# GpSimd multiplies the tables of tiles by the token numbers in half A's routing, in both FFN blocks

**Profile.** One profiled execution on the slowest core, in us unless ns is written; L12 is line 12 of the kernel. 1 busy time (PEld: TensorE's weight loads), 2 busy tenths in 40 slices (PEclk: granted clock), 3 DMA queues, 4 the chain that ended last, 5 costly groups with the idle time before them and its releaser, 6 DMA issues.

```text
span 792.5 us, 17931 instructions
## 1 busy us (share of the span) xinstructions
PE 647.5 (82%) x5502; PEld 526.9 (66%) x5503; DVE 519.1 (66%) x1407; ACT 404.9 (51%) x962; POOL 399.3 (50%) x466
## 2 busy tenths in 40 slices
PE   2728999998679999999999999987827999998200
PEld 1518999997446777777777777764616999998100
DVE  7888644443667888888888887763788344457332
ACT  1634676764216555555555555545812677776000
POOL 4124566664625554555555522224016777777574
PEclk9858999998879999999999999999957999999655
DMA  8793455666554443444444433300603567685654
GB/s 265 245 310 98 132 174 172 165 173 126 145 156 128 121 120 112 122 120 123 122 117 127 114 110 89 101 23 3 213 16 104 176 190 189 167 202 170 212 154 122
DMA packets 94160, 113.48 MB, mean 143 GB/s; under 512 B 11648, under 2 KB 84624, under 8 KB 94096
## 3 DMA queue, kind: packets, MB, share of 16 engines
q1 hardware_dynamic: 80240, 74.87, 29.8%
q0 software_dynamic: 13824, 37.77, 19.6%
q10 hardware_dynamic: 32, 0.02, 0.0%
HBM read 49.30 MB, written 33.55 MB: 105 GB/s over the span
## 4 chain that ended last, share of the span: by engine, by line
PE 64%; DVE 13%; POOL 7%; issue 5%; DMA 5%; ACT 3%; SPq 1%; DVEq 0%; POOLq 0%; ACTq 0%
PE bank L872 14%; PE bank L879 7%; PE bank L479 6%; PE bank L420 6%; PE bank L440 5%; POOL shared L711 5%; PE bank L465 5%; PE bank L427 4%; PE bank L863 4%; PE bank L499 3%; PE bank L443 3%; PE bank L487 2%; DMA shared<-grouped_out,slot 1%; POOL gathered_rows L346 1%; DVE stats L1058 1%
## 5 line engine op out<-in xcount | busy, mean ns | idle before, releaser
L700 POOL DMA_INDIRECT spare<-normed,source x128 | 124.2, 970 | 122.1 <-PE bank L863 57.1
L872 PE MATMUL bank<-xeT,shared 128*128 128x128 f32 x1280 | 174.7, 281 | 0.3
L872 PEld LDWEIGHTS bank<-xeT,shared 128*128 128x128 f32 x1280 | 161.1, 197 | 1.1 <-issue 1.0
L370 POOL TENSOR_SCALAR_AFFINE_SELECT pr<-pr 128x512 f32<-128x512 f32 x128 | 81.1, 657 | 156.9 <-ACT pr L537 156.8
L590 DVE TENSOR_REDUCE mx<-bank 128x2 f32<-128x512 f32 (+1 forms) x192 | 128.3, 687 | 29.8 <-PE bank L443 28.1
L1138 DVE TENSOR_TENSOR hid<-bank,silu 128x128 f32<-128x128 f32 x160 | 46.6, 291 | 120.1 <-ACT silu L992 118.1
L537 ACT ACTIVATE pr<-bank 128x512 f32<-128x512 f32 x192 | 102.8, 608 | 32.1 <-PE bank L465 19.6
L1002 ACT COPY shared<-wgu_sb 128x512 f32 x160 | 97.6, 611 | 25.3 <-DVE eid L1159 16.1
L879 PE MATMUL bank<-wd_sb,hid 128*128 x320 | 99.0, 391 | 7.2 <-DVE hid L1138 6.9
L992 ACT ACTIVATE silu<-bank 128x128 f32<-128x128 f32 x160 | 44.4, 278 | 75.0 <-PE bank L872 74.4
L988 ACT COPY xeT<-bank 128x256 f32<-128x256 f32 x160 | 59.9, 374 | 35.6 <-PE bank L863 28.9
(11 more groups left out here) (175 smaller groups left out, 1054.9 us busy)
## 6 DMA issues: line engine op xcount, KB each, us to landing
grouped_out<-shared SPq DMA_DIRECT2D x160, 128.0 KB
shared<-parts SPq DMA_DIRECT2D x154, 128.0 KB
spare<-parts SPq DMA_DIRECT2D x70, 128.0 KB
normed<-shared SPq DMA_DIRECT2D x16, 512.0 KB, 3.5
wgu_sb<-_L_ffn_gate_up_proj_dram SPq DMA_DIRECT2D x8, 512.0 KB, 8.8
out_dram<-x_sb SPq DMA_DIRECT2D x16, 256.0 KB, 2.8
x_sb<-in_L_attn_x_dram SPq DMA_DIRECT2D x3, 1024.0 KB, 10.1
wd_sb<-in_L_ffn_down_proj_dram SPq DMA_DIRECT2D x4, 512.0 KB, 8.9
```

The lines of the kernel that those rows point to most:

```text
L700: nc.gpsimd.indirect_dma_start(xe[f][r], None, normed, bass.IndirectOffsetOnAxis(source[:, j:j + 1], 0)).then_inc(arrival(f, r), 16)
L872: last = nc.tensor.matmul(bank[2 + u][:, h * P:(h + 1) * P], wgu_tile[u][:, c, h * I:(h + 1) * I], xeT[:, u, c, :], start=(c == 0), stop=( ...
```

**Starting point.**

| what | value |
|---|---|
| time, median of 3 runs | 791.02 us (789.52 to 791.3) |
| profiled execution: its own time / its span | 794.26 us / 792.5 us |
| mean granted TensorE clock | 0.908 of full speed |
| PE busy | 647.5 us (82%) |
| DVE (VectorE) busy | 519.1 us (66%) |
| ACT (ScalarE) busy | 404.9 us (51%) |
| POOL (GpSimd) busy | 399.3 us (50%) |

**Task.**

```python
def ffn(h):                                   # 16 experts, the two best of each token
    x = h.reshape(-1, 256)
    p = sigmoid(x @ gate_w.T); p = p / p.sum(-1, keepdims=True)
    w, idx = top_k(p, 2);      w = w / w.sum(-1, keepdims=True)
    combine = (one_hot(idx, 16) * w[..., None]).sum(1)
    gate, up = split(einsum('th,ehf->etf', x, gate_up_proj), 2)
    y = einsum('eti,eih->eth', silu(gate) * up, down_proj)
    return einsum('eth,te->th', y, combine)
x = x + 0.5 * ffn(layernorm(x))
x = x + attention(layernorm(x))               # 16 heads of 16, causal, f32
x = x + 0.5 * ffn(layernorm(x))
```

**Change tried.** In half A (turns 0 to 3, `turns` is 4) the multiplication of `is_tile` by the token numbers is issued by GpSimd, in both FFN blocks; half B (turns 4 to 7) keeps it on VectorE. GpSimd waits for both comparisons of the turn, multiplies, and gives TensorE its `onehot_ready`. Operands, sizes and buffers are the same.

```diff
@@ ffn_pool, ahead of the fetches @@
+            for k in range(EARLY * TOPK // PLACES):
+                pool.wait_ge(s["match_ready"], 2 * k + 2)
+                tokens = token_h[:, :, :].rearrange("p t k -> p (t k)")[:, k * PLACES:(k + 1) * PLACES]
+                nc.gpsimd.tensor_tensor(is_tile[k % 2][:, 0:DONE, :], is_tile[k % 2][:, 0:DONE, :],
+                                        tokens.unsqueeze(1).broadcast_to([P, DONE, PLACES]), ALU.mult).then_inc(s["onehot_ready"], 1)
             pool.wait_ge(s["source_ready"], 1)
@@ one_hots(k), on VectorE @@
                     .then_inc(s["match_ready"], 1)
-                dve.wait_ge(s["match_ready"], 2 * k + 2)
-                nc.vector.tensor_tensor(is_tile[i][:, 0:n, :], is_tile[i][:, 0:n, :],
-                                        flat(token_h)[:, rs].unsqueeze(1).broadcast_to([P, n, PLACES]), ALU.mult)\
-                    .then_inc(s["onehot_ready"], 1)
+                if k >= turns:
+                    dve.wait_ge(s["match_ready"], 2 * k + 2)
+                    nc.vector.tensor_tensor(is_tile[i][:, 0:n, :], is_tile[i][:, 0:n, :],
+                                            flat(token_h)[:, rs].unsqueeze(1).broadcast_to([P, n, PLACES]), ALU.mult)\
+                        .then_inc(s["onehot_ready"], 1)
```

**Effect.** Change in run time: +0.42%.

The changed kernel takes 794.42 us as a median, against 790.63 us for the kernel before in the same series of 42 runs each. The ratio is 1.0042, with a 95% interval of 1.0029 to 1.0056: 3.3 us slower (0.0042 x 790.63), between 2.3 and 4.4 us. One run of the changed kernel fell into the chip's slower state (847.73 us, at a mean granted clock of 0.803) and is left out of the ratio. The ratio is estimated from all the other runs and not from the two medians, which lie 3.8 us apart, also within the interval.

The account below looks back on a forecast made before the run. VectorE was taken to set the pace in half A; a 1.1 us GpSimd multiplication in the buffer chain ends the matmuls 1.3 us later a block, 2.6 us in all: 793.6 us, in 8 of 10 cases 791.6 to 796.2.

Parts of the forecast that it names:

- Which engine sets the pace, and that a delay is passed on: Half A: VectorE sets the pace; busy 18.16 of the next 20.40 us, it passes delay to the expert tiles.
- What is removed: Half A on VectorE: four multiplications of 0.36 us go, worth 1.27 - 0.97 = 0.30 us a turn.
- The chain of one buffer: Half A: comparisons (0.97 us), GpSimd's multiplication, matmuls (0.94), then comparisons two turns on; two rounds plus one turn's lag.
- 51.3 + 2M: End of half A's last matmuls in us, first block; M is GpSimd's multiplication time, forecast 1.1 us, giving 53.55.
- The price of the multiplication: GpSimd in half A: 0.53 us for one operand, 0.9 with two, plus 0.2 beside VectorE, 1.1 us.
- the first term: GpSimd's two-operand multiplication in half A, from doubling the one-operand slope: 0.9 us.
- the added 0.2 us: Added to GpSimd's multiplication in half A for VectorE working on the same memory: 0.2 us.
- The step that was mis-sized: the conflict: Half A: VectorE working on the same memory lengthens GpSimd's multiplication by 0.2 us.
- The way to the other side: Half A: GpSimd multiplies in VectorE's 0.36 us, chain ends 0.2 us earlier a block, 790.5 us; faster by over 0.2%: 5%.
- the break-even of 0.48 us: Half A: the GpSimd multiplication time at which the change neither gains nor loses, 0.48 us.

Follow-up runs that it names:

- no_overlap: The changed kernel, with each turn's first comparison in half A waiting for GpSimd's multiplication of the turn before; 796.4 us, ratio 1.0080.

**Why the prediction was right, and which term was off.**

**The main cause.** The change is 3.3 us slower (ratio 1.0042, 1.0029 to 1.0056) because half A's routing takes 7.95 instead of 6.18 us in the first block and 7.93 instead of 6.18 us in the second. Two things do it. GpSimd's multiplication takes 0.825 us undisturbed where VectorE's took 0.36 us; and where it meets a comparison of parts on VectorE, one of the two takes longer, 1.40 for 0.825 us or 1.31 for 0.68 us, so most of the work taken off VectorE doesn't run beside it. The conflict is the larger part. On the path through the stage of the changed kernel the first multiplication is 0.57 us longer than undisturbed (1.40 us) and the last comparison of parts 0.63 us longer (1.31 us), 1.2 us of the 1.75 us. In the kernel before, with an operation of the same shape that nobody needs added on GpSimd, the stage grew by 1.89 us by itself; in the changed kernel with four buffers instead of two, where VectorE waits for no matmuls, it was still 1.21 us above before; only 0.54 us came back. And with the two engines kept from overlapping at all, every multiplication took 0.825 us and no comparison was long, so the extra lengths come from the overlap.

**Which engine sets the pace, and that a delay is passed on.** The prediction said that a delay in half A passes on to the end, since VectorE is nearly full behind it (busy for 18.17 of 20.41 us, before and after). Right: from the first write of `source` to the same matmuls of half B it is 20.41 us before and 20.38 us after, and from the first write of `source` in the second block to the end it is 203.83 and 203.94 us. The stages' 3.5 us are the timed 3.3 us within its interval.

**What is removed.** The forecast took 0.30 us a turn off VectorE, 1.27 - 0.97. Too little: 0.97 us is the time from the start of the first comparison to the end of the second, which the chain needs, but the next turn's comparison starts before that end. In the changed kernel a turn begins 0.88 us after the one before it where nothing disturbs it (46.11 to 46.99), so 0.39 us a turn are removed. The forecast's end time did not use the 0.30 us, and the error costs it nothing.

**The chain of one buffer.** Comparisons, GpSimd's multiplication M, matmuls, and only then the comparisons two turns on: this was the forecast's mechanism, with the last matmuls ending at 51.3 + 2M. It is there, as 1.72 us in which VectorE waits for the matmuls ahead of the third turn. With the undisturbed M of 0.825 us the formula gives an end at 52.95 us instead of 52.24 us, so an estimated 0.7 us a block of the added 1.75 us; the rest is put down to the conflict, about 1.1 us, near the 1.2 us of longer operations on the path. When the wait was taken away with four buffers only 0.54 us came back, because VectorE's operations then met GpSimd's instead.

**The price of the multiplication.** From GpSimd's one-operand passes the forecast worked out 0.9 us, and added 0.2 us for VectorE beside it, 1.1 us in all, and with it an end at 53.55 us (its own formula gives 53.5). Undisturbed it is 0.825 us, and 0.976 us on average in the changed kernel. So the first term was slightly too large, by 0.08 us: `no_overlap` shows 825 to 826 ns for all eight multiplications. That a second operand doubles the slope was the author's estimate, and no run shows this multiplication's slope, since it has 128x384 in all of them. In place of the added 0.2 us the changed kernel shows 0.15 us on average, nearly all of it in the first multiplication of each block, which is 0.57 us longer.

**The step that was mis-sized: the conflict.** The forecast saw that VectorE works on the same memory and charged 0.2 us to the multiplication, which stands twice in the chain: 0.4 us a block. Measured, it is 1.2 us a block on the path, because it lengthens the operations of both engines: the first multiplication of a block takes 1.40 us, 0.57 us more, and the comparison of parts in the last turn takes 1.31 instead of 0.68 us, 0.63 us more. That VectorE's own operations would grow was not in the sum at all. The added 1.75 us a block against 1.3 us forecast is this term, partly offset by the too high price of the multiplication, 0.9 for 0.825 us, also twice in the chain. The sum gave 2.6 us more, and the measured difference is 3.3 us. That the forecast of 793.6 us lies only 0.8 us from the measured 794.42 us is in part luck: these two errors work against each other.

Which of the two operations takes longer doesn't follow from the starts that the trace of after records: with VectorE's record 0.02 us behind the multiplication's the multiplication grew (1.40 us), with 0.11 us the comparison did (1.31 us). Nor does the whole length of the other one count: of the 0.825 us in GpSimd's record only 0.63 us hold VectorE up.

**The way to the other side.** It needed a multiplication as fast as VectorE's 0.36 us. It took 0.825 us, over the break-even of 0.48 us that the forecast worked out, and a fast one might have met the conflict too, which no run shows.

**What to carry to other kernels.**

An elementwise operation moved from VectorE to GpSimd saved VectorE 0.39 us a turn here, and each time it met a comparison and VectorE was the one held up, VectorE lost 0.63 of the 0.825 us that GpSimd's operation takes. So don't count on such operations of the two engines running side by side for free: put a loss of this kind into the sum, and look in the trace for instructions of one kind with two different lengths. Ask first whether the operation that moves lies between the busy engine and the next one in line; here it does, so its length and two handovers (0.16 us to GpSimd and 0.05 us to TensorE on the path of the changed kernel, first turn) are new between the comparisons and the matmuls, and two more buffers gave back only 0.54 of 1.75 us. An operation of the same shape, added on the second engine where nobody waits for it, prices the conflict by itself: here 1.89 us a block for four of them. No run here examined operations of VectorE with one operand beside GpSimd's, so whether those are held up too stays open.

**What the runs showed of the hardware that was not expected.**

- GpSimd's 128x384 two-operand operation is recorded at 0.825 us, but holds VectorE's up for only 0.63 us: a comparison of tiles took 0.98 instead of 0.35 us, one of parts 1.31 instead of 0.68 us, and a turn 1.90 instead of 1.27 us. The other 0.2 us cost VectorE nothing.
- Which operation took longer changed with less than 0.1 us of difference between the recorded starts. With a multiplication's record at 47.24 us and a comparison's at 47.26 us the comparison kept its 0.68 us and the multiplication took 1.40 us; with 50.69 and 50.80 us it was the other way round.
- GpSimd's first fetch starts 1.10 us behind the first write of `source` in the kernel before (52.26 to 53.36 us) and 0.47 us behind it in the changed one (54.06 to 54.53 us). With the operations that nobody waits for it was 1.07 us again. Why it differs was not tried, and no gain from it shows: the stretch to half B's matmuls is 20.41 and 20.38 us.
